# First attention: later batches normalised earlier on GpSimd, value matmuls, their copies and the head turns one or two steps later

**Trace summary.** The page is one execution under the profiler, slowest core; times in us unless marked ns, Lnnn a source line. Parts: engine busy times, 40 slices in busy tenths (PEclk is TensorE's granted clock), DMA queues, the critical chain, the costliest instruction groups (busy, mean ns, idle before and its releaser), DMA issues. The chain is left out here.

```text
span 411.1 us, 9261 instructions; the slowest of 8 cores (406.0 to 411.1 us)
## 1 busy us (share of the span) xinstructions
PE 367.9 (90%) x3290; PEld 269.9 (66%) x3290; DVE 248.8 (61%) x787; ACT 258.1 (63%) x600; POOL 153.2 (37%) x325
## 2 busy tenths in 40 slices
PE   4497999999999987999998999999987988999996
PEld 1374566656656644488895655988554456999996
DVE  5974777778788753369475673777555864332121
ACT  5165887888878884786764457424551366775753
POOL 7454363653752212749975541250121110000000
PEclk9798999999999999999999999999998999999999
DMA  6524547355556700580201399120500000000000
GB/s 167 122 63 117 137 113 186 122 147 146 165 157 152 241 2 1 111 289 2 77 2 53 81 301 350 42 77 2 206 2 0 2 1 2 2 2 8 3 0 6
DMA packets 39781, 37.60 MB, mean 91 GB/s; under 512 B 3717, under 2 KB 36664, under 8 KB 38712
## 3 DMA queue, kind: packets, MB, share of 16 engines
q1 hardware_dynamic: 39736, 37.01, 31.6%
HBM read 29.78 MB, written 7.21 MB: 90 GB/s over the span
## 5 line engine op out<-in xcount | busy, mean ns | idle before, releaser
L724 DVE TENSOR_REDUCE a_nmax<-bank 128x2 f32<-128x512 f32 x128 | 82.4, 686 | 28.1 <-PE bank L434 27.5
L657 ACT ACTIVATE a_probs<-bank 128x512 f32<-128x512 f32 x128 | 70.0, 608 | 13.4 <-PE bank L457 12.6
L434 PE MATMUL bank<-ks,qs 96*128 96x256 bf16 x256 | 49.5, 274 | 3.3 <-DMA ks<-a_k_dram 2.5
L2304 PE MATMUL bank<-xnT,expert_weights 128*128 128x128 f32 x384 | 50.9, 277 | 0.0
L457 PE MATMUL bank<-qs,ks 128*128 128x256 bf16 x256 | 49.2, 275 | 1.9 <-ACT qs L625 1.8
L2304 PEld LDWEIGHTS bank<-xnT,expert_weights 128*128 128x128 f32 x384 | 46.5, 192 | 0.7 <-issue 0.4
L1894 DVE TENSOR_REDUCE h_nmax<-bank 128x2 f32<-128x512 f32 (+1 forms) x48 | 29.8, 642 | 12.6 <-PE bank L1879 9.6
L475 PE MATMUL bank<-a_probs,vaug 128*32 128x256 f32 x512 | 35.1, 392 | 2.5 <-ACT a_probs L657 2.5
L1975 ACT ACTIVATE own_probs<-bank 128x512 f32<-128x512 f32 (+1 forms) x48 | 25.9, 562 | 12.9 <-PE bank L1964 12.6
L457 PEld LDWEIGHTS bank<-qs,ks 128*128 128x128 bf16 x256 | 20.9, 97 | 18.2 <-ACT a_probs L657 7.4
L1332 PE MATMUL bank<-xnT,expert_weights 128*128 128x256 f32 x132 | 31.0, 384 | 1.4 <-PEq L89 1.0
(11 more groups left out here) (340 smaller groups left out, 760.5 us busy)
## 6 DMA issues: line engine op xcount, KB each, us to landing
expert_weights<-in_f_weights SPq DMA_DIRECT2D x8, 1024.0 KB, 11.4
expert_weights<-in_f_weights SPq DMA_DIRECT2D x8, 792.0 KB, 6.9
ks<-a_k_dram SPq DMA_DIRECT2D x32, 96.0 KB, 3.5
expert_weights<-in_f_weights SPq DMA_DIRECT2D x4, 768.0 KB, 10.4
qs<-a_q_dram SPq DMA_DIRECT2D x14, 192.0 KB, 3.1
a_k_dram<-a_parts SPq DMA_DIRECT2D x8, 192.0 KB, 2.3
a_q_dram<-a_parts SPq DMA_DIRECT2D x7, 192.0 KB, 2.2
ks<-a_k_dram SPq DMA_DIRECT2D x6, 192.0 KB, 3.2
```

What stands on the lines that cost most here:

```text
L434: i = pe.matmul(bank[:, t * S:(t + 1) * S], q[:, t * P:(t + 1) * P], k, start=True, stop=True)
L657: act.activation(probs[:, h % (2 * QUARTER), :], c.psum[SCB[(H * b + h) % len(SCB)]][:, :], ACT.Exp, scale=SCALE).then_inc(exp_done, 1)
L724: dve.tensor_reduce(nmax[:, h // 8, :, h % 8], c.psum[MAXB[h % 2]][:, :].rearrange("p (t k) -> p t k", t=2), AXX, ALU.max, negate=True).th ...
L2304: i = pe.matmul(bank[:, b * P:(b + 1) * P], self.w[:, e, b, :], h.xnT, start=True, stop=True)
```

**Timings so far.**

| what | us |
|---|---|
| time before, median of 3 runs (lowest to highest) | 417.61 (415.92 to 419.58) |
| span of the profiled execution, slowest core | 411.1 |
| spans of the eight cores in it | 406.0 to 411.1 |
| PE / PEld / DVE / ACT / POOL busy in it | 367.9 / 269.9 / 248.8 / 258.1 / 153.2 |
| of these in 24 us of it, from 16 to 40 us | 18.98 / 14.11 / 17.14 / 13.53 / 9.66 |
| in 20 us of it, from 80 to 100 us | 18.86 / 12.47 / 15.45 / 15.89 / 8.91 |

**Computes.**

```python
def _L0_xattn_ref(x, context, Wq, Wk, Wv, Wo, bo):
    q, k, v = heads(x @ Wq.T), heads(context @ Wk.T), heads(context @ Wv.T)
    att = softmax(einsum('bhqd,bhkd->bhqk', q, k) * scale, axis=-1)
    o = einsum('bhqk,bhkd->bhqd', att, v)
    return o.transpose(0, 2, 1, 3).reshape(b, s, c) @ Wo.T + bo

x = x + _L0_xattn_ref(_layernorm(x, axis=-1), ctx_1024, ...)
x = x + _L0_ffn_ref(_layernorm(x, axis=-1), ...)
...
```

**Modification.** Six of the places in the order of the first attention move. The value matmuls stand after head 2 of each four instead of 1 (`WEIGH_AT`), the copies of their results after heads 2 and 10 instead of 0 and 9 (`LAST_PV_AT`, `PV_AT`), the turn of the second half's heads and VectorE's work on it after head 4 instead of 3 (`LAST_HEADS_AT`, `TAKE_LAST_HEADS_AT`). On GpSimd `normalise(b + PREPARED)` stands first in the loop instead of fourth.

```diff
--- before.py
+++ after.py
@@ -306,11 +306,11 @@
         EPS_MADE, OWN_ROWS_MADE, IDENT_MADE, IDENTB_MADE, PLACE_MADE = 3, 7, 9, 11, 15
         V_AFTER = (7, 8, 9, 11)
 
-        WEIGH_AT, QK_AT, LAST_HEADS_AT, TURN_O_AT, LAST_MAX_AT, OUT_AT, NORM_AT, HEADS_AT, MAX_AT = 1, 3, 3, 7, 6, 11, 11, 15, 13
-
-        TAKE_QK_AT, LAST_PV_AT, TAKE_LAST_MAX_AT, TAKE_O_AT, PV_AT, COPY_NORM_AT, TAKE_MAX_AT = 3, 0, 6, 9, 9, 13, 13
-
-        TAKE_LAST_HEADS_AT, ADD_AT, TAKE_HEADS_AT, MEASURE_AT = 3, 11, 15, 15
+        WEIGH_AT, QK_AT, LAST_HEADS_AT, TURN_O_AT, LAST_MAX_AT, OUT_AT, NORM_AT, HEADS_AT, MAX_AT = 2, 3, 4, 7, 6, 11, 11, 15, 13
+
+        TAKE_QK_AT, LAST_PV_AT, TAKE_LAST_MAX_AT, TAKE_O_AT, PV_AT, COPY_NORM_AT, TAKE_MAX_AT = 3, 2, 6, 9, 10, 13, 13
+
+        TAKE_LAST_HEADS_AT, ADD_AT, TAKE_HEADS_AT, MEASURE_AT = 4, 11, 15, 15
         FIRST_WARM = 9
         PREPARED = 4
 
@@ -897,13 +897,13 @@
 
             pool.wait_ge(weights_in, 16 * 3)
             for b in range(B):
+                if b + PREPARED < B:
+                    normalise(b + PREPARED)
                 split_max(b, 1)
                 if b + 1 < B:
                     take_v(b + 1, 1 - b % 2)
                 if b + 2 < B:
                     split_qk(b + 2)
-                if b + PREPARED < B:
-                    normalise(b + PREPARED)
                 if b + 1 < B:
                     split_max(b + 1, 0)
                 add_bias(b)
```

**Predicted.** TensorE, working nearly all in order, was taken to bound the first attention (15.95 us a batch, about 14 work). Losses of 1.1 less 0.5 given back, over six or seven batches: about 3.5 us longer, 421 us, 8 in 10 between 415 and 425.5.

**Outcome.** The edit cost 1.9% of the run time.

| | before | changed |
|---|---|---|
| time, median (lowest to highest), us | 417.66 (415.92 to 419.58) | 424.81 (423.65 to 427.39) |
| ratio to before, 95% interval | | 1.019 (1.012 to 1.026) |
| span of the profiled execution, slowest core, us | 411.1 | 422.6 |
| spans of the eight cores in it, us | 406.0 to 411.1 | 413.0 to 422.6 |

A forecast was written before the change was run, and what follows sets the result against it.

The forecast's parts named there:

- GpSimd has room to normalise first, and the wait for xn goes: First attention: GpSimd waits up to 6.2 us for maxima, two normalisations (1.57 us) fit; TensorE's 1.5 us wait should vanish.
- The value matmuls' wait for probabilities mostly stays: TensorE, first attention: the 2.0 us wait mostly stays, as the score matmuls now ahead need the same exponent.
- The turn waits 0.3 us more, and the time won at xn goes into it: Turn of the maxima: without the block from 79.05, TensorE waits 0.3 us for GpSimd's last part, ending 79.34.
- The stretch between the two maxima pairs shrinks by only 0.2 us, so 0.8 is lost: Between maxima matmuls of 80.84 and 84.04: 3.2 us shrink by 0.2 when the 1.0 us block leaves, 0.8 lost.
- 0.5 us a batch is given back, where ScalarE no longer waits for the early value copy and where the later block covers the second turn: First attention, each batch: 0.5 us set against 1.1 us of losses, from ScalarE's value copy and the second turn.
- The rival, that VectorE's backlog would shrink because its maxima come more evenly, for 414 us: First attention: stalls at xn and probabilities both go, 3.5 us, time 414 us; faster by over 1% got chance 0.2.
- 0.5 to 0.6 forecast: Net lengthening of one batch of the first attention in us: 1.1 lost less 0.5 given back.
- the predicted losses: First attention, TensorE: 1.1 us a batch, from 0.3 at the turn of the maxima and 0.8 between maxima matmuls.

The follow-up runs named there:

- both repairs: Changed kernel with VectorE's measuring behind head 14 and the turn of the first half's maxima and its copies one head later; ratio 1.014 (1.003 to 1.026).

**Why the change cost time, and how far the prediction saw it.**

**The cause.** Moving the blocks of value matmuls by one head took them out of two places where each hid a latency. With that one constant put back, and all else of the change kept, the kernel took 418.55 us, 1.004 times the kernel of before (interval 1.000 to 1.009), where the whole change made it 1.019 times (424.81 us, 1.012 to 1.026); the batch fell from 17.16 to 15.47 us. The two places are these.

- Ahead of the turn of the maxima TensorE now has too little to do while VectorE reduces (0.69 us) and GpSimd splits (about 1.4 us). It stands there 6.9 us over the stage instead of 0.7. With the turn alone moved behind the block again the wait was gone and the kernel took 421.63 us (1.014 times before).
- Between the last maxima pair of a batch and the third of the next, VectorE measures, takes heads and reduces, and the third pair needs one of only two banks. TensorE waits 7.4 us instead of 0.6. With the measuring alone moved ahead, the wait fell to 3.5 us and the kernel took 423.54 us (1.018 times before), so for this half the waits show the mechanism and the time does not.

Measuring ahead and turn behind together gave a batch of 15.67 us, below the 15.95 of before, so these two account for what the order lost. Its runs of 418.3, 419.8 and 424.0 us (1.014 times before, 1.003 to 1.026) are too few to say how much of the loss came back in time. Against them stand gains of 5.7 us: the waits for xn (1.8 us), for probabilities (2.3 of 2.5) and for the stack copies (1.6 of 2.0) went. TensorE's clock is not a rival: between 24 and 200 us its granted clock was 0.50 for 1.3 us before and for 2.1 us in the changed kernel, on the mean of the cores, while their mean span grew by 9.3 us.

**The prediction, step by step.** It said 421 us, 3.5 us longer, with 415 to 425.5 us as its range. The time came out at 424.8 us: inside the range and on the side forecast, but with twice the cost.

- *GpSimd has room to normalise first, and the wait for xn goes*: right. With that move alone the wait was gone, the batch 0.48 us shorter, the maxima's parts no later. By itself it won nothing (416.11 against 416.44 us): TensorE then waited 3.7 us on the mean of the cores for the loads of the stacks, where it had waited 1.8, and its granted clock was 0.50 for 3.4 us instead of 1.3.
- *The value matmuls' wait for probabilities mostly stays*: wrong. It fell from 2.5 to 0.2 us, and no wait of that size came at the scores in its place (0.3 us). With the blocks put back and all else kept it was 2.4 us again, so it hangs on where the block stands; the scores that now precede it found the exponent done.
- *The turn waits 0.3 us more, and the time won at xn goes into it*: right for three of seven batches, 0.84 us measured against 0.3 + 0.5. What ended last there was ScalarE's copy of xnT (82.93), which the prediction did not name, 0.06 us behind GpSimd's part (82.87). In the other four the wait is for GpSimd and is 1.2 us (the first batch) or 1.05 (the last three, where no tokens are normalised); the prediction took all batches as the same. The interval from one turn of o to the next, the length of a batch, grew by 1.2 us in the earlier batches and by 1.75 us in the late one that compares best (14.13 to 15.88).
- *The stretch between the two maxima pairs shrinks by only 0.2 us, so 0.8 is lost*: right. It takes 2.99 us (85.01 to 88.00) where it took 3.20.
- *0.5 us a batch is given back, where ScalarE no longer waits for the early value copy and where the later block covers the second turn*: this is the step that failed. (In what follows the third pair of maxima matmuls is that of a step, and the eighth is the last one that the turned half of the maxima needs.) The rest of a batch is from the turn of the maxima to the last pair (1.98 us in the changed kernel, 83.03 to 85.01) and from the third pair to the eighth (88.00 to 80.26 + 17.16 = 97.42, so 9.42 us). The two blocks that moved in hold 1.0 us each; without them that is 9.4 us. Before, the same parts took 0.88 (79.96 to 80.84) and 8.47 us (84.04 to 76.56 + 15.95), 9.35 us in all. So nothing was given back, and the 0.5 us is missing in every one of the batches. The gains are there, but not in these parts: the wait for probabilities that went lies in the stretch between the maxima pairs, whose length VectorE's chain now sets, and the shorter wait for the stack copy is met by a new, short wait for VectorE. The third pair behind the turn of o waits for its bank as well: its weight load stands idle for 0.40 us, and the pair starts 0.51 us behind the scores ahead of it, where 0.22 us is usual, so that 0.3 us is lost. That makes 1.2 us a batch instead of the 0.5 to 0.6 forecast, about 7.5 us over the stage instead of 3.5.

The two instructions of before (core 1) from which these parts were measured:

```profile
76.56 0.38 PE L434 MATMUL bank<-ks,qs 96*128 96x256 bf16 x2
...
79.96 0.27 PE L441 MATMUL bank<-identb,a_nparts 128*32 128x128 bf16 x2
```

The short wait, in the changed kernel's timeline (core 7):

```profile
78.70 0.11 PEld L434 LDWEIGHTS bank<-ks,qs 96*128 96x128 bf16 x2 [0.40 <-DVE a_nmax L724]
```

- *The rival, that VectorE's backlog would shrink because its maxima come more evenly, for 414 us*: wrong for the time. The stalls at xn and at the probabilities did both go, but new ones came: VectorE's idle time in front of its reductions rose from 28.1 to 42.2 us. It has more time on the whole, but its work still comes in bursts (three reductions in a row from 87.26), and at the burst its first result is now wanted about 1 us sooner.

The Trainium skill, "Perfetto Trace Analysis", section "Optimization Strategy", says that the same gap coming back on the engine that should be saturated can mean that there is not enough PSUM for the next tile. The trace agrees in part: the gap of 1.08 us comes back in batch after batch, and what is missing is one of the two maxima banks. But with the same two banks it fell to 0.42 us when VectorE did its measuring one head earlier, so the order on the engine that frees the banks sets it as well. A third bank was not tried, as all eight are in use.

**What stays open.** Why the loads of the stacks come late. In the kernels with the shorter batches the waits for them were longer (1.8 us on the mean of the cores before; 3.7, 4.2 and 5.5 us in kernels with batches of 15.47, 15.47 and 15.67 us). Beside most of the longer ones TensorE's granted clock was 0.50 for a time: with both repairs one core waited 3.3 us for a stack and then needed 1.94 us for a block of value matmuls that takes 1.07 us at the full clock. Waits and lower clock together fit with gains in the order not reaching the time, but that is one profiled execution of each kernel, and no experiment removed them. Loading the next stage's weights behind all stacks brought the wait from 3.7 to 2.8 us and no time.

**What to carry to other kernels.**

A block of work on the busiest engine is also a cover for whatever latency runs beside it. Before moving it, go from every producer in the stretch it leaves to the next instruction that needs the result, add up the chain (here 0.7 us of reduction and 1.4 us of splitting; 0.7 of measuring, 0.6 of heads, 0.7 of reduction) and compare it with the work that is left in between; if the chain is longer, move the consumer with the block. And do not set a give-back against such losses unless it can be named wait by wait, in a stretch that the losses do not already count: here the predicted losses were nearly right and the predicted give-back was not there.

**What the runs showed of the hardware that was not expected.**

Waits that follow from the order of instructions came out the same on all eight cores (7.4 to 7.5 us for VectorE, 4.4 for GpSimd), while waits for small transfers in the same stage went from 0.7 to 4.5 us between cores of one execution. A saving of 1.8 us of the first kind (the waits for xn) left the time of the slowest core where it was (ratio 1.000, 0.997 to 1.003).

Longer waits for these transfers mostly came with a lower clock. In the eight profiled executions every stretch between 24 and 152 us in which TensorE's granted clock was 0.50 stood beside one of the longer waits for a stack, though some long waits (up to 2.8 us) passed without one. On the core that waited 3.3 us, a block of 16 value matmuls then took 1.94 us instead of 1.07.
